# Value products of the first chunk summed by feature, 256 columns to a loaded matrix, in a four-layer hybrid kernel

### What is the reference?

```python
# x: (2, 1024, 128); H = 16 heads, D = 64; band: |i - j| <= 16
def attn_a(x):                      # x is already layer-normed
    q, k, v = ((x @ W).reshape(b, t, H, D) for W in (W_q, W_k, W_v))
    attn = ((q + content_bias) . k  +  (q + relative_bias) . rel_keys) / sqrt(H * D)
    p = softmax(attn, outside the band -10000)
    out = (p @ v).reshape(b, t, H * D)
    return out @ W_o + b_o
def ffn(x):
    xr, xk = (mu * x + (1 - mu) * x_prev for mu in (mu_r, mu_k))
    return sigmoid(xr @ W_r.T) * (square(relu(xk @ W_k.T)) @ W_v.T)

x = x + attn_a(layernorm(x))
x = x + ffn(layernorm(x))
x = x + attn_b(layernorm(x))        # 16 heads, elu + 1, rotary numerator over a plain denominator
x = x + ffn(layernorm(x))
```

### What was edited?

For chunk 0 alone, `values_out` is replaced. `features_out` loads wvo of a head and streams 256 tokens (two blocks) of zh past it, so the sum has features on the partitions and tokens in the columns. When 16 heads are summed, ScalarE copies the 128 x 256 result to SBUF (`keep_sums`), and TensorE turns it back to tokens with two transposes (`turn_sums`). The steps of `weigh_values` stand elsewhere between the products, the second half is turned after `scores(1, 0)`, and VectorE's `first_sum(0)` and ScalarE's `rstd_in(0)` are split or moved in the order of their engines. Chunk 1 keeps `values_out`.

```diff
-Y_BANKS = ((4, 7), (4, 2))
+Y_BANKS = ((7, 4), (4, 2))
+SUM_BANKS = (4, 3)
+        y_sum = fbuf[:, 7 * CH:8 * CH].rearrange("p (a t) -> p a t", a=2)

# TensorE
+            def features_out(half, heads):
+                t.wait_ge(ze_ev, steps_before(0, 2 * half + 1))
+                t.wait_ge(zo_ev, steps_before(0, 2 * half + 1))
+                for h in heads:
+                    mm = t.matmul(ps[:, SUM_BANKS[half], 0:2 * P], wvo[:, h, :], zh[:, h, 2 * half * P:2 * (half + 1) * P],
+                                  start=(h == 0), stop=(h == H - 1))
+                if heads[-1] == H - 1:
+                    mm.then_inc(ysum_ps, 1)
+
+            def turn_sums(half):
+                t.wait_ge(ysum_ev, half + 1)
+                for k in range(2):
+                    mm = t.transpose(ps[:, Y_BANKS[0][half], k * P:(k + 1) * P], y_sum[:, half, k * P:(k + 1) * P], ident[:])
+                mm.then_inc(y_ps, 1)
...
                     scores(c, p)
+                    if (c, p) == (1, 0):
+                        turn_sums(1)
...
                     for v in range(1, CB):
                         weigh_values(c, v)
-                    for k in range(CB):
-                        values_out(c, k)
-                        if k < 2:
-                            weigh_values(c, CB + 2 * k)
-                            weigh_values(c, CB + 2 * k + 1)
+                    features_out(0, left)
+                    weigh_values(c, CB)
+                    weigh_values(c, CB + 1)
+                    features_out(0, right)
+                    weigh_values(c, CB + 2)
+                    weigh_values(c, CB + 3)
+                    features_out(1, left)
+                    turn_sums(0)
+                    features_out(1, right)

# ScalarE
+            def keep_sums(half):
+                if half == 0:
+                    a.wait_ge(rel_stored_late, 16 * CB)
+                a.wait_ge(ysum_ps, half + 1)
+                a.copy(y_sum[:, half, :], ps[:, SUM_BANKS[half], 0:2 * P]).then_inc(ysum_ev, 1)
...
-                if c == 1:
-                    rstd_in(0)
...
                     if p + AHEAD[c] < NP_:
                         evac_proj(c, p + AHEAD[c])
+                    if (c, p) == (1, 0):
+                        rstd_in(0)
...
                     for v in range(NS):
                         evac_even(c, v)
+                    keep_sums(0)
+                    keep_sums(1)

# VectorE: first_half() adds blocks 0 and 1 to x; first_sum(0) is left with blocks 2 and 3 and the statistics
                 if c == 1:
-                    first_sum(0)
+                    first_half()
                 for p in range(NP_ + 1):
                     if p < NP_:
                         add_relative(c, p)
+                    if (c, p) == (1, 0):
+                        first_sum(0)
```

More of the change, by code:

```diff
@@ L337, in program @@
         out_stored, shifted = sems("out_stored shifted")
+        ysum_ps, ysum_ev = sems("ysum_ps ysum_ev")
         LAST = len(UNITS) + 1
@@ L1014, in _ @@
             BEHIND = {1: turn_in, 2: gate_key, 3: value}
+            left, right = range(NP_), range(NP_, H)
             t.wait_ge(band_loaded, 16)
@@ L1074, in _ @@
                         weigh_values(c, v)
-                    for k in range(CB):
-                        values_out(c, k)
-                        if k < 2:
-                            weigh_values(c, CB + 2 * k)
-                            weigh_values(c, CB + 2 * k + 1)
-            left, right = range(NP_), range(NP_, H)
+                    features_out(0, left)
[7 more added lines that the diff above has]
+                    features_out(1, right)
             turn_mid(0)
@@ L1583, in _, with add_values, first_half @@
             X1_OF = [(0, 2), (2, 3), (3, 4)]
+            def add_values(u, half):
+                at = unit_rows(u)[2].start + 2 * (half - X1_OF[u][0])
+                d.wait_ge(y_ps, half + 1)
+                d.tensor_tensor(x1[:, at:at + 2], blocks(ps[:, Y_BANKS[half // 2][half % 2], 0:2 * P]),
+                                x_tok[:, 2 * half:2 * half + 2, :], ALU.add).then_inc(x1_done, 1)
+            def first_half():
+                d.wait_ge(residual_ready, 1)
+                for g in range(len(REL_PARTS)):
+                    d.wait_ge(rel_stored[g], 16)
+                d.wait_ge(rel_stored_late, 16 * CB)
+                add_values(0, 0)
             def first_sum(u):
                 first, n, at, _ = unit_rows(u)
[L1588 to L1597, removed]
+                for half in range(max(X1_OF[u][0], 1), X1_OF[u][1]):
+                    add_values(u, half)
                 d.wait_ge(x1_done, X1_OF[u][1])
```

### Where does the old version spend its time?

The page is one execution under the profiler, slowest core; times in us unless marked ns, Lnnn a source line. Parts: engine busy times, 40 slices in busy tenths (PEclk is TensorE's granted clock), DMA queues, the critical chain, the costliest instruction groups (busy, mean ns, idle before and its releaser), DMA issues.

```text
span 224.4 us, 4891 instructions; the slowest of 8 cores (220.8 to 224.4 us)
## 1 busy us (share of the span) xinstructions
PE 210.2 (94%) x1945; PEld 143.6 (64%) x1946; DVE 158.7 (71%) x264; ACT 138.0 (61%) x241; POOL 100.1 (45%) x130
## 2 busy tenths in 40 slices
PE   6899997989999999998798999999999999999993
PEld 2665665766888966667587788867654454455552
DVE  6663796886623099979839688876569978888443
ACT  2415686876422059987664665667869978888212
POOL 0171379468518513556709139200658616540000
PEclk9999999999999999999799999999999999999999
DMA  6949799922599400000000004200000000000000
GB/s 122 295 140 243 170 279 289 193 48 79 177 208 218 78 3 0 3 0 3 1 0 3 0 22 117 79 0 0 3 0 0 3 0 0 3 0 3 1 3 23
DMA packets 12694, 15.78 MB, mean 70 GB/s; under 512 B 864, under 2 KB 9600, under 8 KB 12288
## 3 DMA queue, kind: packets, MB, share of 16 engines
q1 hardware_dynamic: 12672, 15.46, 28.0%
HBM read 12.50 MB, written 2.97 MB: 69 GB/s over the span
## 4 chain that ended last, share of the span: by engine, by line
PE 60%; ACT 11%; DMA 10%; DVE 9%; issue 4%; SPq 2%; POOL 2%; DVEq 0%; ACTq 0%
PE ps L849 13%; PE ps L984 9%; PE ps L964 7%; PE ps L841 6%; DMA arena<-in_value 4%; DMA relative<-fbuf 4%; PE ps L1004 4%; PE ps L807 3%; ACT arena L1386 2%; PE ps L816 2%; DMA ident<-in_ident 2%; ACT arena L1391 2%; SPq L496 2%; PE ps L788 2%; DVE sm L1564 2%
## 5 line engine op out<-in xcount | busy, mean ns | idle before, releaser
L1725 DVE RECIPROCAL arena<-ps 128x257 f32<-128x257 f32 x23 | 40.0, 1767 | 8.7 <-PE ps L964 8.7
L849 PE MATMUL ps<-wvo,arena 128*128 128x128 f32 x256 | 31.3, 279 | 0.4 <-ACT kbuf L1331 0.4
L849 PEld LDWEIGHTS ps<-wvo,arena 128*128 128x128 f32 x256 | 29.4, 192 | 3.1 <-issue 1.3
L573 POOL TENSOR_TENSOR sm<-sm,mx 128x512 f32<-128x512 f32 x16 | 16.7, 1044 | 26.1 <-DVE mx L1568 26.1
L964 PE MATMUL ps<-xw,kbuf 32*128 32x257 f32 x256 | 22.9, 425 | 1.1 <-ACT arena L1386 0.6
L1386 ACT ACTIVATE arena<-ps 128x771 f32<-128x771 f32 x23 | 18.7, 812 | 6.8 <-PE ps L964 6.5
L1564 DVE TENSOR_TENSOR sm<-ps,rm 128x512 f32<-128x512 f32 x16 | 17.2, 1076 | 5.8 <-PE ps L807 4.6
L568 POOL TENSOR_TENSOR rm<-rm,mask 128x512 f32<-128x512 f32 x12 | 14.0, 1190 | 15.5 <-DMA rm<-relative 15.5
L1391 ACT ACTIVATE arena<-arena 128x771 f32<-128x771 f32 x23 | 19.5, 846 | 0.6
L1581 DVE COPY arena<-ps 128x512 f32<-128x512 f32 x16 | 10.9, 680 | 11.8 <-PE ps L841 11.7
L841 PE MATMUL ps<-pt,xw 64*128 64x128 f32 (+1 forms) x192 | 18.4, 335 | 0.0
(11 more groups left out here) (193 smaller groups left out, 405.3 us busy)
## 6 DMA issues: line engine op xcount, KB each, us to landing
rm<-relative SPq DMA_DIRECT2D x12, 256.0 KB, 5.1
xw<-normalised SPq DMA_DIRECT2D x4, 512.0 KB, 10.3
relative<-fbuf SPq DMA_DIRECT2D x6, 264.0 KB, 2.7
rest_in<-in_rest SPq DMA_DIRECT2D x1, 1545.5 KB, 15.3
band<-in_band SPq DMA_DIRECT2D x1, 1028.0 KB, 8.6
xw<-rotated SPq DMA_DIRECT2D x8, 128.5 KB, 2.8
rm<-relative SPq DMA_DIRECT2D x8, 128.0 KB, 3.9
arena<-in_value SPq DMA_DIRECT2D x1, 1024.0 KB, 9.7
```

The source lines that it names most:

```text
L573: g.tensor_tensor(v, v, mx[:, n % 2].unsqueeze(2).broadcast_to([P, CB * 2, WIN]), ALU.subtract).then_inc(sub_done, 1)
L849: mm = t.matmul(ps[:, Y_BANKS[c][k // 2], (k % 2) * P:(k % 2 + 1) * P], zh[:, h, k * P:(k + 1) * P], wvo[:, h, :], start=(h == 0), stop=(h ...
L1725: d.reciprocal(recips(n)[:, ACT_ROWS, :], ps[:, fourth_bank(n), 0:NQ]).then_inc(r_dve, 1)
```

### What were the times without the change?

| | |
|---|---|
| time, median of 2 runs | 228.1 us (227.42 to 228.79) |
| the profiled execution's own time | 226.24 us |
| its span | 224.4 us |
| PE busy | 210.2 us (94%), 1945 matmuls |
| weight loads (PEld) busy | 143.6 us (64%), 1946 loads |
| VectorE (DVE) busy | 158.7 us (71%) |
| ScalarE (ACT) busy | 138.0 us (61%) |
| GpSimd (POOL) busy | 100.1 us (45%) |
| PE's share of the chain that ended last | 60% |

### Did it help?

New time over old: 1.0122, so slower.

| | before | changed |
|---|---|---|
| time, median | 226.82 us (26 runs) | 229.61 us (27 runs) |
| ratio to the kernel before, 95% interval | | 1.0122, 1.0093 to 1.0151 |
| the profiled execution's own time | 226.24 us | 230.15 us |
| its span | 224.4 us | 228.3 us |
| PE busy, matmuls | 210.2 us, 1945 | 212.2 us, 1885 |

The change made the kernel 1.2% slower. The ratio leaves out executions in which some cores ran clearly longer at a lower mean clock. These are the chain's lines of the changed kernel, slowest core, from the first weighing matmul to the first gate product (start us, us, what). Of TensorE, L844 is `weigh_values`, L862 `features_out`, L871 `turn_sums`, L810 `scores` and L889 the gate product; of VectorE, L1615 is the copy of the odd heads, L1598 `add_relative`, L1623 the addition to x, L1647 the statistics and L1654 the normalising. They answer to the earlier trace rows.

A forecast was written before the change was run, and what follows sets the result against it. The prediction took TensorE alone to set the pace between the two loops. From 228.1 us it added 2.6 us of later normalising and subtracted 0.5 us of slack, giving 230.2 us, range 227.3 to 231.9 us.

The forecast's parts named there:

- TensorE sets the pace between the loops, and two copies would no longer be hidden: Between the loops: only TensorE's matmuls set the time; products wait twice for VectorE's copies, about 0.9 us idle each.
- 256 columns win 1.0 us over two times 128: Chunk 0's value products: 128 records take 14.9 us; 64 of 256 columns should take 13.9 us, winning 1.0 us.
- Two transposes between the loops cost 0.22 us: TensorE before the second loop: two transposes give back 0.22 us, since four take 0.44 us.
- The second loop starts 1.0 us later: Start of the second loop: waits 1.8 plus transposes 0.2 minus streaming 1.0 makes 1.0 us later.
- VectorE gets the second half later and loses the hiding of the reciprocal deviation: Early second loop: scores, transposes and 1.7 us `add_relative` come first, reciprocal wait shows 0.5 us; normalising ends 2.6 us late.
- Some slack later returns half a microsecond: After normalising: VectorE and TensorE are nearly full, so little is made up; later slack returns 0.5 us.
- The strongest way to the other side: Between the loops and after: copies hide, 1 us of streaming stays won, softmax chain starts earlier; kernel takes 226.9 us.

### Why the prediction came out right, and which of its steps did not

The forecast was 230.2 us, from 227.3 to 231.9 us, and 229.61 us were measured. The main cause of the loss: the wider products win under half a microsecond, while the sums by feature, as they were arranged, cost 1.7 us of TensorE waiting for copies, 0.2 us of transposes between the loops, and 1.1 us by VectorE's order behind them. The balance, 2.6 us, is all but 0.1 us of the 2.7 us (1.2% of the time) that the changed kernel needs more from the first weighing matmul to the end.

- **TensorE sets the pace between the loops, and two copies would no longer be hidden, about 0.9 us each.** Right. The changed kernel's chain shows 0.86 us twice. Waits of that kind alone, put into the kernel before, moved the start of the second loop from 22.69 to 24.44 us after the first weighing matmul and the end from 167.05 to 168.8 us; with weighing steps set between so that the copies run behind matmuls, the changed kernel started the second loop at 22.71 instead of 24.28 us and ended at 168.15 instead of 169.74 us.
- **256 columns win 1.0 us over two times 128.** The direction was right, the size was off by more than two: 14.90 us of products became 14.49, 0.41 us. The step that failed took an average over whole groups of products, 116 ns a record, as the price of a narrow product, and set it against a steady price for the wide one. In the steady stream the starts are 111.6 ns apart at 128 columns and 215.8 ns at 256, so a pair wins 7.4 ns, and 64 pairs 0.47 us. The rest of the 116 ns is about 0.2 us at each change between weighing steps and products (32 records took 3.77 us, not 3.57), and the wide products pay that too (16 took 3.69 us, not 3.45); only the last 16, behind the transposes, took 3.46 us. With 128-column products in the changed kernel and nothing else altered, the second loop started 0.47 us later. Why so little: 215.8 ns for 256 columns are 0.84 ns a column, and at that price 128 columns alone would stream in 108 ns. The narrow products, one weight load to a record, were already within 4 ns of it, so the loads were nearly all hidden. The Trainium skill (TensorE: Matmul & The Clock Gate, section "LDWEIGHTS (loading the stationary operand)") puts a load of 128 columns at 128 / 1.2 = 107 ns, so by its figure load and stream are level at 128 columns. The traces don't show that figure by itself: a load's record lasts 186 to 192 ns, longer than the 111.6 ns from one narrow record to the next, so that these records overlap.
- **Two transposes between the loops cost 0.22 us.** Right: 0.22 us in the chain.
- **The second loop starts 1.0 us later.** It started 1.59 us later: 1.72 of waits, less 0.41, plus 0.22, leaves 1.53 us, and nearly all of the miss is that of the streaming.
- **VectorE gets the second half later and loses the hiding of the reciprocal deviation: 2.6 us late in all, so 1.6 us more than the loop's start.** The mechanism was right and the size too large: 1.1 us. Putting VectorE's and ScalarE's new order into the kernel before, with TensorE untouched, moved the first gate product from 33.21 to 34.31 us and the end by 1.1 us. Two terms came out much as forecast: VectorE sits idle for the 1.05 us of scores at the start of the second loop, and its wait for the reciprocal deviation shows as 0.66 us (87.48 to 88.14 us in the changed kernel's chain), where 0.5 us were forecast. What the sum left out is a relief: in the old order VectorE's normalising ran beside a GpSimd operation that held it up by 0.73 us, and in the new order it doesn't (last section).
- **Some slack later returns half a microsecond.** This step failed: nothing came back. The delay was 2.70 us at the gate, 2.69 at the first product of chunk 1 and 2.69 at the end.
- **The strongest way to the other side, copies hidden, the streaming gain kept and the softmax chain started earlier, for 226.9 us.** Half of it exists. Once weighing steps are set between so that the copies are hidden, the second loop starts as early as before the change, at 22.71 us: 0.49 us won by the wider products pay for 0.22 us of transposes and 0.26 us for a pair of weighing steps that had to be split. GpSimd's first subtraction of the softmax does start 0.6 us earlier in the new order, but VectorE's normalising ends 1.1 us later, and the gate waits for that. By the marks the kernel is 1.1 us slower than before the change, and the ratio shows no gain: 1.0036 (0.9986 to 1.0086).

In all, 2.1 us of loss were forecast and 2.8 us measured. Two nearnesses are luck. The forecast of 2.6 us at the gate came so near to 2.70 us because two errors cancel: 0.6 us too little between the loops, 0.5 us too much behind them. And 230.2 us came within 0.6 us of the measured time because the sum set out from 228.1 us, the median of two runs, where 26 runs gave 226.82 us: 1.3 us too much in the base against 0.7 us too little in the loss.

Whether VectorE's order or the detour through ScalarE is to blame for the last 1.1 us has no single answer. In the kernel before the order alone costs it. In the changed kernel with the sums turned back ahead of the scores and the old order, the gate came at 35.70 instead of 35.91 us: the order's cost goes, and a second loop that starts 0.90 us later takes its place. Whether both can be avoided, by hiding the last copy as well, was not tried.

### What carries over to other kernels?

Take the worth of a wider product from the spacing of the records in a steady stream, at both widths: an average over a group holds the price of starting it, which the new form pays again. A product that spans two blocks waits for the copies of both; count the distance from each copy to its first reader, and put other matmuls of at least the copy's length between. Where one engine runs without a gap and the next one works in order behind it, look where the latency of a result that needs a copy and a turn will fall: in both orders tried here it was paid, by 1.1 us in VectorE's queue or by 0.90 us in TensorE's.

### What did the runs show of the hardware?

One operation of VectorE took three times its usual length beside one of GpSimd. Before the change, the four normalising operations of VectorE (L1614, 128 x 128 each) run beside GpSimd's subtraction of the maxima (L573). The instructions of that line, core 0, duration in ns min/median/max, and GpSimd's piece in the timeline:

```profile
L1614 DVE TENSOR_SCALAR fbuf<-fbuf,mv,rstd x4: 336/337/1065, 82.1 to 83.6; 128x128 f32<-128x128 f32 x4
```

```profile
82.29 1.07 POOL L573 TENSOR_TENSOR sm<-sm,mx 128x512 f32<-128x512 f32 x1 [5.99 <-DVE mx L1568]
```

In the changed kernel the same four, with GpSimd idle:

```profile
L1654 DVE TENSOR_SCALAR fbuf<-fbuf,mv,rstd x4: 340/340/346, 88.1 to 88.9; 128x128 f32<-128x128 f32 x4
```

The long one starts at 82.38 us, 0.09 us after GpSimd's operation, and ends at 83.45 us, 0.08 us after it; the one before it, started at 82.13 us, took its usual 338 ns. In all 24 core executions of the three kernels with the old order it lasts 1064 to 1069 ns and ends 81 to 86 ns after GpSimd's operation; in the four kernels with the new order all four operations take 335 to 347 ns. So it was held until GpSimd was done. The two operations meet in the same way each time, and whether VectorE stood still or crept until then these traces don't tell. The Trainium skill (SBUF — State Buffer, section "SBUF: two separate sides") tells of a port pair that VectorE and GpSimd share as "an **exclusive lock**, not a bandwidth split": against a VectorE operation that runs in a two-port mode or has two inputs in SBUF, the one that starts first has the pair for its whole instruction, and the other blocks. The trace fits it: the operation that started after GpSimd's was held to its end, and the one that started before it was not.

The clock's dips: in the profiled executions the granted clock fell to the lower level, 1.2 GHz, for 3.4 us at about 37 us or between 109 and 116 us, once at 11 us, in some cores and not in others; in many it also fell in the last few microseconds, where the end did not move. TensorE had been busy 4.20 of 6 us ahead of the dip shown above. One near 110 us moved the end by 1.4 us (168.44 against 167.05 us before the change, 171.1 against 169.74 changed). Of the core executions compared, 39 of 160 of the changed kernel and 13 of 112 of the kernel before had a mean granted clock below 0.9935 (one dip of 3.4 us makes it about 0.992). Whether the change makes dips likelier was not settled; the 2.7 us in cores without one need no such help.
